# The norm between two stages, made block by block inside the first of them

## What was changed

The separate norm stage is taken out. In the expert stage DVE computes a block's statistics one step after its add, POOL takes the power with an exponent of -0.5 for that block, and DVE normalizes the block some steps later. The statistics of the fourth block of an iteration follow its last add; it is normalized in the next iteration, the last one of all behind the loop. DVE's second loop, and POOL's, are now written out as straight code for the 8 iterations instead of hardware loops. PE's and ACT's programs are the same.

```diff
@@ expert_stage: tiles n_st, n_mv, n_ve, n_rstd, n_half and six semaphores n_... are added
...
-            stage(NI)
-            for j in range(2):
-                low_unit(0, j)
-            with pool.Fori(1, NI - 1) as i:
+
+            def power(b):
+                pool.wait_ge(n_kept, count(b + 1))
+                pool.tensor_tensor(n_rstd[:, b:b + 1], n_ve[:, b:b + 1], n_half[:], ALU.pow).then_inc(n_powered, 1)
+
+            pool.wait_ge(n_half_set, count(1))
+            for i in range(NI - 1):
                 stage(NI + i)
-                for j in range(2):
-                    low_unit(i, j)
+                if i > 0:
+                    power(4 * i - 1)
+                low_unit(i, 0)
+                power(4 * i)
+                low_unit(i, 1)
+                power(4 * i + 1)
+                power(4 * i + 2)
             stage(2 * NI - 1)
+            power(4 * NI - 5)
...
-            for j in range(2):
-                low_unit(NI - 1, j)
+            low_unit(NI - 1, 0)
+            power(4 * NI - 4)
+            low_unit(NI - 1, 1)
+            for b in range(4 * NI - 3, 4 * NI):
+                power(b)
...
-            with dve.Fori(0, NI) as i:
+            dve.memset(n_half[:], -0.5).then_inc(n_half_set, 1)
+
+            def statistics(b):
+
+                dve.wait_ge(added, count(b + 1))
+                dve.bn_stats(n_st[:, b % 2], X[:, b]).then_inc(n_stats, 1)
+                dve.wait_ge(n_stats, count(b + 1))
+                dve.bn_aggr(n_mv[:, b], n_st[:, b % 2]).then_inc(n_means, 1)
+                dve.wait_ge(n_means, count(b + 1))
+                dve.tensor_scalar(n_ve[:, b:b + 1], n_mv[:, b, 1:2], EPS_LN, None, ALU.add).then_inc(n_kept, 1)
+
+            def normal(b):
+                dve.wait_ge(n_powered, count(b + 1))
+                dve.tensor_scalar(X[:, b], X[:, b], n_mv[:, b, 0:1], n_rstd[:, b:b + 1],
+                                  ALU.subtract, ALU.mult).then_inc(n_applied, 1)
+
+            for i in range(NI):
                 dve.wait_ge(gated, count(UN * i))
...
+                    if s >= 14 and (s - 14) % (NE + 1) == 0 and s < UN:
+                        statistics(4 * i + (s - 14) // (NE + 1))
+                    if s == UN + 4:
+                        statistics(4 * i + 3)
+                    if s == 6 and i > 0:
+                        normal(4 * i - 1)
+                    if s == 22:
+                        normal(4 * i)
+                    if s == UN + 3:
+                        normal(4 * i + 1)
+                        normal(4 * i + 2)
+            normal(4 * NI - 1)
...
-            norm_stage(nc, X, "_n1")
             feature_stage(nc, X, c, feature)
```

More of the change, by code:

```diff
@@ L386, in expert_stage @@
         cfs = sb("e_cfs", [P, 2, 4, NE + 1])
+        n_st = sb("e_n_st", [P, 2, 6])
+        n_mv = sb("e_n_mv", [P, NBLK, 2])
+        n_ve = sb("e_n_ve", [P, NBLK])
+        n_rstd = sb("e_n_rstd", [P, NBLK])
+        n_half = sb("e_n_half", [P, 1])
         sl = sb("e_sl", [P, 3, P])
@@ L422, in expert_stage @@
         added = sem("e_added")
+        n_half_set = sem("e_n_half_set")
+        n_stats = sem("e_n_stats")
+        n_means = sem("e_n_means")
+        n_kept = sem("e_n_kept")
+        n_powered = sem("e_n_powered")
+        n_applied = sem("e_n_applied")
         block = ctx.enter_context(nc.Block())
```

## The program it belongs to

```python
def _layernorm(x, axis=-1, eps=1e-05):
    m = jnp.mean(x, axis=axis, keepdims=True)
    v = jnp.var(x, axis=axis, keepdims=True)
    return (x - m) / jnp.sqrt(v + eps)

def _L0_ffn_ref(x, gate_w, w1, w2, w3, sw1, sw2, sw3, expert_bias):
    ...
    for e in range(NUM_EXPERTS):
        m = (expert_ids == e)[:, None]
        h = jax.nn.silu(routed @ w1[e].T) * (routed @ w3[e].T)
        out_r = out_r + jnp.where(m, h @ w2[e].T, jnp.zeros((), routed.dtype))
    shared = jax.nn.silu(xf @ sw1.T) * (xf @ sw3.T) @ sw2.T
    out_r = (out_r.astype(jnp.float32) * scores_sorted[:, None]).astype(x.dtype)
    out = shared.at[tok_idx].add(out_r)
    return out.reshape(bs, slen, dim)

x = L0_attn_x                                    # (16, 256, 128)
x = _layernorm(x + _L0_attn_ref(x, ...), axis=-1)
x = _layernorm(x + _L0_ffn_ref(x, ...), axis=-1)     # this norm
x = _layernorm(x + _L1_attn_ref(x, ...), axis=-1)
x = _layernorm(x + _L1_ffn_ref(x, ...), axis=-1)
```

## The kernel as it stood

| what | us |
|---|---|
| time, median of 3 runs | 4784.36 (4775.87 to 4785.08) |
| the profiled execution's own time | 4782.15 |
| its span in the profile | 4780.4 |
| PE busy | 4240.7 (89%) |
| DVE busy | 4081.5 (85%) |
| ACT busy | 3053.0 (64%) |
| POOL busy | 3026.4 (63%) |

### Profiler output for the unedited kernel

The page is one execution under the profiler, slowest core; times in us unless marked ns, Lnnn a source line. Parts: engine busy times, 40 slices in busy tenths (PEclk is TensorE's granted clock), DMA queues, the critical chain, the costliest instruction groups (busy, mean ns, idle before and its releaser), DMA issues.

```text
span 4780.4 us, 164817 instructions
## 1 busy us (share of the span) xinstructions
PE 4240.7 (89%) x70208; PEld 3352.6 (70%) x70208; DVE 4081.5 (85%) x6282; ACT 3053.0 (64%) x5515; POOL 3026.4 (63%) x1586
## 2 busy tenths in 40 slices
PE   5698699999668999999999999999989999999996
PEld 4565377877656777777777777777767777777775
DVE  4344699999789998999999999899999999999995
ACT  3365333333156777777777777777777777777773
POOL 0222566666267777677777777767677677777762
PEclk9699799999889999999999999999999999999998
DMA  1234000000023233332333323332242332423232
GB/s 50 78 127 141 0 1 0 0 0 0 19 61 70 61 74 88 72 74 62 75 86 74 75 64 90 74 77 66 65 100 62 75 69 65 96 67 78 64 67 66
DMA packets 237661, 302.78 MB, mean 63 GB/s; under 512 B 92500, under 2 KB 127832, under 8 KB 236504
## 3 DMA queue, kind: packets, MB, share of 16 engines
q1 hardware_dynamic: 221752, 247.08, 22.6%
q0 software_dynamic: 15264, 46.14, 3.1%
HBM read 50.37 MB, written 28.84 MB: 17 GB/s over the span
## 4 chain that ended last, share of the span: by engine, by line
DVE 41%; PE 15%; issue 8%; POOL 5%; ACT 3%; DMA 0%; POOLq 0%; DVEq 0%; SPq 0%
DVE raw L1906 10%; DVE raw L1913 8%; DVE mx L1964 3%; DVE ss L1900 3%; DVE E L1970 3%; PE shared L1565 3%; PE acc L1672 2%; DVE den L1977 2%; POOL spare L2129 2%; PE sco L1640 2%; POOL raw L2137 2%; DVE hT L2027 2%; PE shared L1567 2%; PE shared L1566 2%; ACT raw L1783 1%
## 5 line engine op out<-in xcount | busy, mean ns | idle before, releaser
L2137 POOL TENSOR_TENSOR raw<-raw,rs 128x1024 f32<-128x1024 f32 x384 | 793.4, 2067 | 885.5 <-DVE rs L1934 549.3
L2129 POOL TENSOR_TENSOR spare<-raw,table 128x1024 f32<-128x1024 f32 x384 | 971.9, 2541 | 62.8 <-DVE raw L1913 47.1
L1913 DVE TENSOR_TENSOR raw<-raw,spare 128x1024 f32<-128x1024 f32 x384 | 736.5, 1918 | 13.2
L1906 DVE TENSOR_TENSOR raw<-raw,table 128x1024 f32<-128x1024 f32 x384 | 668.2, 1740 | 89.3 <-POOL spare L2129 87.6
L1783 ACT ACTIVATE raw<-shared 128x512 f32<-128x512 f32 x768 | 463.4, 603 | 297.7 <-PE shared L1567 268.4
L1565 PE MATMUL shared<-wqkv_lo,xT_hi 128*128 128x512 f32 x1152 | 550.2, 478 | 57.6 <-DVE xT_lo L1943 48.1
L2154 POOL TENSOR_TENSOR E<-E,rden 128x512 f32<-128x512 f32 x384 | 553.7, 1462 | 30.6 <-DVE rden L1979 30.5
L1900 DVE TENSOR_REDUCE ss<-spare 128x16 f32<-128x1024 f32 x384 | 463.6, 1207 | 46.9 <-ACT spare L1788 46.4
L1620 PE MATMUL trn<-ident,raw 128*128 128x128 f32 x3072 | 484.4, 280 | 7.6 <-POOL raw L2137 4.0
L1566 PE MATMUL shared<-wqkv_hi,xT_lo 128*128 128x512 f32 x1152 | 462.9, 402 | 0.1
L1788 ACT ACTIVATE spare<-shared 128x512 f32<-128x512 f32 x768 | 461.5, 601 | 1.9 <-DVE ss L1900 1.9
(11 more groups left out here) (208 smaller groups left out, 9734.1 us busy)
## 6 DMA issues: line engine op xcount, KB each, us to landing
Vw<-V SPq DMA_DIRECT2D x1344, 128.0 KB
xs<-X SPq DMA_DIRECT2D x144, 128.0 KB, 2.1
Vw<-V SPq DMA_DIRECT2D x192, 64.0 KB
e_plain<-in_L_ffn_W SPq DMA_DIRECT2D x16, 704.0 KB, 4.7
split_hi<-e_high POOLq DMA_DIRECT2D x16, 704.0 KB, 5.9
split_lo<-e_low POOLq DMA_DIRECT2D x16, 704.0 KB, 7.1
wqkv_hi<-split_hi POOLq DMA_DIRECT2D x30, 256.0 KB, 3.1
wqkv_lo<-split_lo POOLq DMA_DIRECT2D x30, 256.0 KB, 3.2
```

Source lines behind the costliest of these rows:

```text
L1906: dve.tensor_tensor(x, x, table[:, part, 0, k][:, None, :].to_broadcast([P, H, HD]), ALU.mult).then_inc(cos_part, 1)
L1913: dve.tensor_tensor(x, x, t2[:, part], ALU.add).then_inc(summed, 1)
L2129: pool.tensor_tensor(dst, src, by[:, None].to_broadcast([P, H, 2, 32]), ALU.mult).then_inc(sin_part, 1)
L2137: pool.tensor_tensor(x, x, rs[:, at:at + H][:, :, None].to_broadcast([P, H, HD]), ALU.mult).then_inc(rotated, 1)
```

## Timing with the edit

The edit hardly moved the run time (-0.36%).

The changed kernel takes 4764.63 us (median; 4760.66 to 4770.15), the kernel before 4784.36 us in the same comparison: the ratio is 0.9964 with a 95% interval of 0.9954 to 0.9974, so 12.4 to 22.0 us less. The forecast was 4764 us.

What follows compares the result with a forecast made beforehand. The prediction took the kernel to be serial between the last expert add and the norm's end. Sum: 4784.4 - 20.6 + 1 = 4764.8 us; it predicted 4764 us, range 4753 to 4774.

Steps and rivals of the forecast that it cites:

- serial stretch: From the last expert add's end to the norm's end: 22.1 us, all on the path, with only one block remaining.
- a forecast of 1.5: After the last add, one block's statistics, aggregate, addition, power and application remain, with hand-overs about 1.5 us.
- POOL's power of one column: In the last block's remaining norm, POOL's one power was estimated at 0.35 us, including a fixed part.
- One stage boundary of about 1.7 us remains: After the norm, before the next stage: one boundary of about 1.7 us remains and is not counted.
- forecast gain of 20.6 us at the boundary: Between last expert add and norm's end: 22.1 us shrink to about 1.5, a gain of 20.6 us.
- The other blocks' work in DVE's waits: Expert loop: 31 blocks' in-line work, about 0.9 us of DVE each, mostly fits its waits; 1 us allowed in all.
- the forecast's fear of 0.12 us for each step of straight code: Unrolled DVE code or inserted waits delay 288 steps by 0.12 us: 35 us added, about 4799 us; chance of slower 0.04.
- The product behind a block's statistics: In the expert loop, a 0.65 us insertion delays the next product by about 0.2 us, which PE's buffers should absorb.
- the 19.6 of the forecast: Whole kernel: the net saving, from 20.6 us gained at the end less 1 us allowed for in-line work.

## Looking back

### Why the prediction was right, and where its terms were not

The measured time of 4764.63 us and the ratio of 0.9964 (0.9954 to 0.9974) agree with the forecast of 4764 us. The main cause is the one it named: the norm between the stages ran while PE did nothing and the next stage waited, and in line it hardly costs anything. With the norm stage left out and nothing put in its place the kernel took 4761.33 us, and the feature stage began 2.45 us instead of 23.8 us after the last expert add: the serial stretch is worth 21 us. With the norm in line it begins 5.9 us after that add. Two things put back a part of what is gained.

**The serial stretch, forecast 22.1 us: right.** From the last add's end to the norm's end it took 22.1 us; now it takes 1.7 us, against a forecast of 1.5. POOL's power of one column took 0.55 us, not the estimated 0.35.

**"One stage boundary of about 1.7 us remains": wrong, it took 4.2 us.** This is the term of the sum that was mis-sized: with the 0.2 us by which the serial stretch was too long, it brings the forecast gain of 20.6 us at the boundary down to the measured 17.9. The expert block ends only when POOL has drained, that is when the record that closes its program of the block ends, and that took until 2.9 us after its last power. With POOL's 34 transfers of that stage issued by SP, the drain ended 0.07 us after the power, and the feature stage began 3.45 us after the add. With POOL waiting for its own last power instead, the drain still took 2.84 us. Before, POOL had nothing to do after its last transfer at 463.3 us and drained beside DVE's last steps, until 0.8 us after DVE's last add; the serial norm stage then had a boundary of its own, at which POOL drained in 0.05 us. The 1.7 us were read from that boundary, which has vanished. What follows the drain is about as long as that boundary was: in the changed kernel another 1.7 us pass until the feature stage's first copy, of which SP spends 1.4 on raising 24 semaphores one after the other (477.81 to 479.19), and the copy waits for the last of them. The Trainium skill says, in "DMA: Bandwidth & Descriptors", section "SWDGE vs HWDGE vs iDMA", that descriptors of a transfer issued by POOL are computed by software on GpSimd and those issued by SP by hardware. The run with the transfers on SP agrees in so far as the drain goes with POOL's own issuing (0.07 us against 2.9). But the last of the 34 transfers had landed at 472.8 us, 1.9 us before the power's end, so the drain waited for neither descriptors nor data of theirs, and what POOL does in it is not shown.

**The other blocks' work in DVE's waits, 1 us allowed in all: right.** An iteration took 34.74 us against 34.67, and the kernel before with its loops written out, without the norm in line, took 34.75. So the forecast's fear of 0.12 us for each step of straight code did not come true either. The product behind a block's statistics came 0.05 us late (0.89 us after its predecessor instead of 0.84), not 0.2. With the statistics made twice an iteration took 34.83. In that run the product behind a doubled set came 0.77 us late (1.61 us after its predecessor instead of 0.84), and two products later DVE was waiting for ACT again.

**Not foreseen: the first step of the loop, 2.4 us.** POOL's program now waits for the exponent of its powers ahead of the copy that stages the loop's first block, and DVE set it only behind the routing chain. The copy came at 192.46 us, 13 us after POOL had come free, and the first product 4.35 us after the coefficients instead of 0.71. With the memset at the start of DVE's program this was 0.79 us and the kernel took 4760.38 us. The 2.4 us are read from the traces; the intervals of the two kernels' times overlap. The new wait stood in the diff, in the order of POOL's waits, and no row of the profile before shows it.

**The sum came out right although two of its terms didn't, and in part by luck.** From the routing's first operation to the last layer's first memset, where the code differs, the two traces show 13.6 us less, not the 19.6 of the forecast. The measured median difference is 19.7 us, with an interval of 12.4 to 22.0. The last layer, whose code is the same, took 3475.0 us in the profile before and 3468.3 after; over all eight profiles of this study (the two kernels and six variants) it lies between 3468.1 and 3479.2, in no order of the changes. TensorE's granted clock goes with it: by the traces' clock records it stood at the lower of its two levels (1.2 GHz) for 205.0 us of the last layer before and for 177.8 after. The timed executions agree. A straight line through the 69 whose mean clock is on record, with a level of its own for each kernel, puts the changed kernel 11.6 us (standard error 1.2) below the one before at the same mean clock; that is rather too little, since the 23.8 us that became 5.9 ran at a mean granted clock of 0.52 and their absence alone lifts the mean. So 13.6 us are shown to be the change's own, and the other 6 go with a higher clock in the last layer. Whether the change brings that clock about, or chance, stays open.

### What to carry to other kernels

A row-wise norm that stands alone between two stages can be moved into the stage before it at almost no price, if the engine that does it waits in each step longer than the inserted piece, or has as much room over the next two or three steps. Place a new wait in an in-order program behind everything that doesn't need it, and set constants at the program's start. When the last work of a block moves, ask which engine now ends last there, its drain included, and don't carry over the price of a boundary that stood elsewhere.

### What the runs showed of the hardware that was not expected

POOL's drain at a block's end grows with the transfers that POOL issued in it. In the changed kernel's expert block, with 34 of them, it ended 2.87 us after the last power (477.57 against 474.70), 84 ns for each. In the last layer's block, with 72 of them, it ended 5.97 us after the last power (4762.22 against 4756.26), 83 ns for each. In the feature stage, where POOL issues none, and in the expert block with SP issuing them, it ended within 0.1 us of POOL's last work. The proportion rests on two counts, and on drains that began after the transfers had landed: in the kernel before, whose expert block has the same 34, the drain ended 5.61 us after the last issue (468.90 against 463.29) and 1.4 us after the last landing at 467.46. In the last layer the output had landed at 4759.8 us, so the kernel's last 2.4 us are this drain.

The last layer took 3468.1 to 3479.2 us in eight profiled executions of kernels whose code there is the same. The executions with a mean granted clock of 0.964 over the span have the shortest ones (3468.1 and 3468.3), those with 0.959 and 0.960 the longest (3475.0, 3476.5 and 3479.2), and those with 0.961 and 0.962 lie between (3471.8 to 3472.3). By the traces' clock records, TensorE stood at 1.2 GHz for 177.7 and 177.8 us of the last layer in the two shortest ones, for 188.7 to 213.4 us, in no strict order, in the next five, and for 219.5 us in the longest. This order is observed; what sets it was not tried.
